# Values from dense token tiles, placed by transfers inside the chip's memory

**Profiler page.** How to read it: one execution, slowest core, us unless ns; L and a number is a source line. 1 busy time by engine, 2 the same in 40 slices (tenths; PEclk the granted TensorE clock), 3 DMA queues, 4 the chain that set the end, 5 groups by cost and what they waited for, 6 DMA issues and landing times. The chain is left out here.

```text
span 641.3 us, 11494 instructions
## 1 busy us (share of the span) xinstructions
PE 572.7 (89%) x4405; PEld 424.3 (66%) x4405; DVE 355.0 (55%) x949; ACT 226.9 (35%) x537; POOL 176.8 (28%) x229
## 2 busy tenths in 40 slices
PE   3299899999999999999999999999999899896680
PEld 2175477776767788767677787767677678685230
DVE  2126676774467763874586555844866756445130
ACT  2203355323266532231484323313744231540130
POOL 5005554323335303222353032032541300100112
PEclk9999989999999999999999999999999999998685
DMA  9490120000100010120100100101900029504100
GB/s 231 104 288 1 38 76 3 1 1 1 39 2 2 2 38 1 50 65 1 39 3 2 38 2 0 40 1 51 374 10 2 2 87 346 169 1 137 52 3 6
DMA packets 23225, 36.94 MB, mean 58 GB/s; under 512 B 2598, under 2 KB 18696, under 8 KB 23167
## 3 DMA queue, kind: packets, MB, share of 16 engines
q1 hardware_dynamic: 20418, 34.19, 17.3%
q10 hardware_dynamic: 1774, 1.49, 0.8%
q0 software_dynamic: 976, 0.47, 0.6%
HBM read 30.99 MB, written 5.59 MB: 57 GB/s over the span
## 5 line engine op out<-in xcount | busy, mean ns | idle before, releaser
L838 PE MATMUL ps<-a2T,glu_area 128*128 128x296 f32 x352 | 89.3, 414 | 2.8 <-ACT a2T L1017 2.8
L838 PEld LDWEIGHTS ps<-a2T,glu_area 128*128 128x128 f32 x352 | 66.3, 190 | 23.0 <-issue 3.0
L861 PE MATMUL ps<-a2T,gate_area 128*128 128x296 f32 x256 | 72.3, 422 | 1.9 <-ACT a2T L1014 1.9
L871 PE MATMUL ps<-gate_area,hid 128*128 128x256 f32 (+1 forms) x320 | 73.1, 383 | 0.0
L1227 POOL TENSOR_TENSOR mix<-mix,share 128x592 f32<-128x592 f32 x32 | 40.1, 1254 | 105.9 <-DVE share L1428 105.9
L871 PEld LDWEIGHTS ps<-gate_area,hid 128*128 128x128 f32 (+1 forms) x320 | 57.1, 182 | 11.5
L733 PE MATMUL ps<-front,hid 128*128 128x256 f32 (+1 forms) x240 | 56.0, 390 | 0.7 <-issue 0.7
L861 PEld LDWEIGHTS ps<-a2T,gate_area 128*128 128x128 f32 x256 | 45.6, 190 | 16.7 <-issue 5.4
L850 PE MATMUL ps<-glu_area,hid 128*128 128x256 f32 (+1 forms) x240 | 54.4, 379 | 0.0
L733 PEld LDWEIGHTS ps<-front,hid 128*128 128x128 f32 (+1 forms) x240 | 44.1, 187 | 11.0 <-issue 2.5
L850 PEld LDWEIGHTS ps<-glu_area,hid 128*128 128x128 f32 (+1 forms) x240 | 43.2, 182 | 11.6 <-issue 4.5
(11 more groups left out here) (187 smaller groups left out, 896.1 us busy)
## 6 DMA issues: line engine op xcount, KB each, us to landing
front<-in_x SPq DMA_DIRECT2D x11, 576.0 KB, 5.7
front<-in_L_ffn_exp_wi SPq DMA_DIRECT2D x3, 1024.0 KB, 11.0
front<-in_L_ffn_exp_wo SPq DMA_DIRECT2D x3, 1024.0 KB, 12.6
mix<-in_L_ffn_exp_wi SPq DMA_DIRECT2D x3, 1024.0 KB, 10.4
mix<-in_L_ffn_exp_wo SPq DMA_DIRECT2D x3, 1024.0 KB, 12.8
glu_area<-in_L_attn_w SPq DMA_DIRECT2D x3, 640.0 KB, 7.3
token_rows<-y SPq DMA_DIRECT2D x3, 528.0 KB, 3.1
gate_area<-in_L_ffn_gate_wi SPq DMA_DIRECT2D x1, 1024.0 KB, 11.3
```

Of the source, the lines that this page charges most:

```text
L838: mm = pe.matmul(bank(kind, g, i)[:, 0:HALF], w[:, k, :], a2T[:, k, n * HALF:(n + 1) * HALF], start=(k == 0), stop=(k == DM - 1))
L861: mm = pe.matmul(bank("gate", g, i)[:, 0:HALF], gwi_s[:, k, f * P:(f + 1) * P], yT[:, k, n * HALF:(n + 1) * HALF], start=(k == 0), stop=(k ...
L871: mm = pe.matmul(bank("logit", g, t)[0:n, 0:D], hidT[:, f, a:a + n], gwo_s[:, f, :], start=(f == 0), stop=(f == FT - 1))
```

**Timings so far.**

| what | value |
| --- | --- |
| time, median of 3 (lowest to highest) | 643.37 us (643.09 to 644.23) |
| the profiled execution: time, span | 643.17 us, 641.3 us |
| TensorE (PE) busy | 572.7 us, 89% |
| VectorE (DVE) busy | 355.0 us, 55% |
| ScalarE (ACT) busy | 226.9 us, 35% |
| GpSimd (POOL) busy | 176.8 us, 28% |
| mean granted TensorE clock | 0.969 |

**Task.**

```python
proj = jnp.einsum('bnf,df->bnd', patches, W) + b
h = jnp.concatenate([cls, proj], axis=1) + pos_enc
...
def attention(x, wq, wk, wv, wo):
    q = (x @ wq).reshape(b, s, N_HEADS, HEAD_DIM)
    k = (x @ wk).reshape(b, s, N_HEADS, HEAD_DIM)
    v = (x @ wv).reshape(b, s, N_HEADS, HEAD_DIM)
    q = apply_rope(q, cos, sin)
    k = apply_rope(k, cos, sin)
    scores = jnp.einsum('bqhd,bkhd->bhqk', q, k) * scale
    scores = jnp.where(mask[None, None], scores, jnp.finfo(scores.dtype).min)
    probs = jax.nn.softmax(scores, axis=-1)
    out = jnp.einsum('bhqk,bkhd->bqhd', probs, v).reshape(b, s, -1)
    return out @ wo
...
h = x + attention(layernorm(x, ln1_g, ln1_b), wq, wk, wv, wo)
out = h + silu(layernorm(h) @ w1) * (layernorm(h) @ w3) @ w2
```

**Change tried.** The values of a group become 5 jobs, one for each dense tile: two products of up to 128 tokens by 256 into half a bank. ScalarE copies each to staging rows, the first 4 tiles into what is the place of the hidden rows 6 and 7 of the gate network, the last into a new tile. SyncE then issues 20 transfers a group from the staging rows to `V`, one for each part of an image within a tile, each counted on one of two semaphores (images 0 to 7, and 8 to 15). The first product with the values of each half waits for its ten transfers, and the gate network's hidden rows from number 6 on wait for all twenty of the group whose attention runs beside them. The first group's jobs stand in a slightly different order, and the 27 padding columns of `a1T` are gone.

```diff
--- before.py
+++ after.py
@@ -129,14 +129,28 @@
 
 
 def values(g):
-    return [("v", g, i) for i in range(PAIRS // 2)]
+    return each_tile("v", g)
+
+
+def image_parts(h):
+
+    for b in range(h * GI // 2, (h + 1) * GI // 2):
+        a = b * SEQ
+        while a < (b + 1) * SEQ:
+            n = min((b + 1) * SEQ, (a // P + 1) * P) - a
+            yield b, a - b * SEQ, a // P, a % P, n
+            a += n
+
+
+PARTS = len(list(image_parts(0)))
+assert PARTS == len(list(image_parts(1)))
 
 
 def head_jobs():
     return (
         each_tile("embed", 0) + [("a1", 0, 0), ("a1", 0, 1), ("a1", 0, 2), ("qk", 0, 0), ("qk", 0, 1), ("qk", 0, 2), ("a1", 0, 3), ("a1", 0, 4)]
-        + [("qkT", 0, 0), ("qk", 0, 3), ("qkT", 0, 1), ("qk", 0, 4), ("qkT", 0, 2), ("v", 0, 0), ("qkT", 0, 3), ("v", 0, 1), ("qkT", 0, 4),
-           ("v", 0, 2), ("v", 0, 3)]
+        + [("qkT", 0, 0), ("qk", 0, 3), ("qkT", 0, 1), ("qk", 0, 4), ("v", 0, 0), ("qkT", 0, 2), ("v", 0, 1), ("v", 0, 2), ("qkT", 0, 3), ("v", 0, 3),
+           ("v", 0, 4), ("qkT", 0, 4)]
     )
 
 
@@ -358,12 +372,12 @@
 
 
         XC = PATCH * SIDE
-        front = Area("front", 2 * XC + 2 * GRID * P + QK_RING * 2 * D + 2 * 2 * D + DM * (GT + PAST) + PK * D + NT * D + DM * 2 * D + DM * D)
+        front = Area("front", 2 * XC + 2 * GRID * P + QK_RING * 2 * D + 2 * 2 * D + DM * GT + PK * D + NT * D + DM * 2 * D + DM * D)
         xin = front.cut(2 * XC).rearrange("p (b n) -> p b n", b=2)
         xp = front.cut(2 * GRID * P).rearrange("p (u w n) -> p u w n", u=2, w=GRID)
         qk = front.cut(QK_RING * 2 * D).rearrange("p (b n) -> p b n", b=QK_RING)
         swapped = front.cut(2 * 2 * D).rearrange("p (b n) -> p b n", b=2)
-        a1T = front.cut(DM * (GT + PAST)).rearrange("p (k n) -> p k n", k=DM)
+        a1T = front.cut(DM * GT).rearrange("p (k n) -> p k n", k=DM)
         WT = front.cut(PK * D).rearrange("p (k n) -> p k n", k=PK)
         table = front.cut(NT * D).rearrange("p (t n) -> p t n", t=NT)
         wqk_s = front.cut(DM * 2 * D).rearrange("p (k n) -> p k n", k=DM)
@@ -401,6 +415,9 @@
         yT = a2T
         hid_area = sb("hid", [P, FT * GT])
         hidT = hid_area[:].rearrange("p (f n) -> p f n", f=FT)
+
+        v_rows = hid_area[:, GLU * GT:GLU * GT + (NT - 1) * D].rearrange("p (t n) -> p t n", t=NT - 1)
+        v_last = sb("v_last", [P, D])
         gT = hidT[:, 0:GLU, :]
         patT = hidT[:, 0:PK, :]
         act_area = Area("act_area", 6 * HALF)
@@ -512,6 +529,7 @@
         y_ready = sem("y_ready")
         qk_ready = sem("qk_ready")
         kx_ready = sem("kx_ready")
+        v_in = [sem(f"values_in{h}") for h in range(2)]
         kT_ready = sem("kT_ready")
         exp_ready = sem("exp_ready")
         share_ready = sem("share_ready")
@@ -639,6 +657,16 @@
                 sp.wait_ge(xp_ready, CH + i - 1)
                 load_pixels(g, c)
 
+            def place_values(g):
+
+                for h in range(2):
+                    for b, first, t, at, n in image_parts(h):
+                        if first == 0 or at == 0:
+                            read_of(sp, "v", g, t)
+                        src = v_rows[at:at + n, t, :] if t < NT - 1 else v_last[at:at + n, :]
+                        row = PITCH * (b % 2) + first
+                        sp.dma_start(V[row:row + n, b // 2, :], src).then_inc(v_in[h], 16)
+
             def store_result(g):
                 all_read(sp, "w2", g, range(NT))
                 store(sp, out, h0[g % 2], g, h2_out)
@@ -648,17 +676,21 @@
                 store(sp, rows, y, g, row_out)
 
             load_next(1, 2)
+            place_values(0)
             load_next(2, 0)
             load_next(2, 1)
             store_result(0)
+            place_values(1)
             load_next(2, 2)
             store_rows(0)
             load_next(3, 0)
             load_next(3, 1)
             store_result(1)
+            place_values(2)
             load_next(3, 2)
             store_rows(1)
             store_result(2)
+            place_values(3)
 
             def load_wi(e):
                 sp.dma_start(ewi[e], exp_wi[e].rearrange("(k p) n -> p k n", p=P)).then_inc(ew_in[e], 16)
@@ -667,7 +699,7 @@
                 sp.dma_start(ewo[e], exp_wo[e].rearrange("(f p) n -> p f n", p=P)).then_inc(ew_in[e], 16)
 
 
-            full_of(sp, "v", LAST, PAIRS // 2 - 1)
+            full_of(sp, "v", LAST, NT - 1)
             all_read(sp, "qkT", LAST, range(NT))
             for e in range(3):
                 load_wi(e)
@@ -751,21 +783,15 @@
                     mm = pe.transpose(bank("qkT", g, t)[:, m * P:m * P + n], qk[0:n, t % QK_RING, m * P:(m + 1) * P], ident[0:n, 0:n])
                 filled(mm, "qkT", g, t)
 
-            def value(g, i):
-
-                vacant_for(pe, "v", g, i)
-                if i == 0:
-                    all_read(pe, "a1", g, range(NT))
-                if g == 0 and i == 0:
+            def value(g, t):
+                a, n = TILES[t]
+                vacant_for(pe, "v", g, t)
+                read_of(pe, "a1", g, t)
+                if g == 0 and t == 0:
                     pe.wait_ge(setup_done, 1)
-                to = bank("v", g, i)
-                for p in range(2):
-                    for k in range(DM):
-                        for j in range(2):
-                            a = (4 * i + 2 * p + j) * SEQ
-                            mm = pe.matmul(to[PITCH * j:PITCH * (j + 1), p * D:(p + 1) * D], a1T[:, k, a:a + PITCH], wv_s[:, k, :],
-                                           start=(k == 0), stop=(k == DM - 1), skip_group_check=True)
-                filled(mm, "v", g, i)
+                for k in range(DM):
+                    mm = pe.matmul(bank("v", g, t)[0:n, 0:D], a1T[:, k, a:a + n], wv_s[:, k, :], start=(k == 0), stop=(k == DM - 1))
+                filled(mm, "v", g, t)
 
             def score(g, i):
                 b = banks.bank("score", g, i)
@@ -799,8 +825,8 @@
             def attend(g, i):
                 pair, j = i // 2, i % 2
                 vacant_for(pe, "out", g, i)
-                if i == 0:
-                    all_read(pe, "v", g, range(PAIRS // 2))
+                if i % PAIRS == 0:
+                    pe.wait_ge(v_in[i // PAIRS], 16 * PARTS * (g + 1))
                 if j == 0:
                     read_of(pe, "turn", g, 2 * pair)
                     read_of(pe, "turn", g, 2 * pair + 1)
@@ -1036,9 +1062,11 @@
                 act.activation(kT[:, :, a:a + n], src[:, DM:2 * DM, 0:n], ACT.Copy).then_inc(kT_ready, 1)
                 emptied(act.activation(qT[:, :, a:a + n], src[:, 0:DM, 0:n], ACT.Copy, scale=float(HD) ** -0.5), "qkT", g, t)
 
-            def value(g, i):
-                full_of(act, "v", g, i)
-                emptied(act.activation(V[:, 2 * i:2 * i + 2, :].rearrange("p a n -> p (a n)"), bank("v", g, i), ACT.Copy), "v", g, i)
+            def value(g, t):
+                n = TILES[t][1]
+                full_of(act, "v", g, t)
+                dst = v_rows[0:n, t, :] if t < NT - 1 else v_last[0:n, :]
+                emptied(act.activation(dst, bank("v", g, t)[0:n, 0:D], ACT.Copy), "v", g, t)
 
             def powers(g, s):
                 read_of(act, "score", g, s)
@@ -1247,7 +1275,6 @@
             pool.memset(zero_rows, 0.0).then_inc(const_ready, 1)
             clear_class_columns(0)
             pool.memset(minus_half[:], -0.5)
-            pool.memset(a1T[:, :, GT:], 0.0)
             pool.memset(qT[:, :, GT:], 0.0)
             pool.memset(selcum[:], 0.0)
             pool.memset(v8[:], 1.0)
@@ -1483,6 +1510,9 @@
 
             def hidden(g, i):
                 n, f = i // FT, i % FT
+                if i == GLU:
+                    for h in range(2):
+                        dve.wait_ge(v_in[h], 16 * PARTS * min(g + 2, GROUPS))
                 read_of(dve, "gate", g, i)
                 dve.scalar_tensor_tensor(hidT[:, f, n * HALF:(n + 1) * HALF], ex[:, i % 3, :], LA, lin[:, i % 3, :], ALU.subtract, ALU.min).then_inc(hid_ready, 1)
```

**Outcome.** Run time went up by 4.1%.

The kernel after takes 669.25 us (median of 4 runs, 668.36 to 670.21) beside 643.80 us before on the same chip (4 runs): 1.0406 times, interval 1.0389 to 1.0422. It is slower by 25.4 us. The profiled execution took 670.06 us with a span of 668.3 us and a mean granted clock of 0.943, beside 0.969 before.

What follows compares the result with a forecast made beforehand. TensorE was taken to set the pace: 8 us saved in groups 1 to 3 plus 2.2 us in the first, about 10.3 us, gave 633.0 us, with 630.0 to 637.5 in 8 of 10 cases.

Steps and rivals of the forecast that it cites:

- What TensorE saves: Value products take 4.6 us a group instead of 7.15, saving 2.6 to 2.7 us each, 8 us for groups 1 to 3.
- the gain of the first group: Scores begin earlier, but TensorE must wait for the eviction of the last queries and keys turn; counted as 2.2 us.
- That TensorE sets the pace there: Around the value products TensorE is 90% busy or more in nearly every slice, so saved work comes off the end.
- Which waits matter: Hidden row 6 waits first for the transfers, with some 3 us to spare; the first product with values comes later.
- When the transfers land: Twenty issues at 0.50 us take 10 us: begun at about 441 us, issued by 451, landed by about 454.
- The strongest way to the other side: If small transfers take 0.9 us each to issue, hidden row 6 waits past 461 us every group: 647 us; slower 0.06.

**Why the prediction was wrong.**

**The cause.** The prediction expected 633.0 us. Each group's values are placed by twenty transfers, twelve of them of 37 rows. They take 27.8 us from the first issue to the last landing, because those of 37 rows run on a single DMA engine. The gate network's hidden row 6 must wait for all of them, as its place is where the values are staged. That wait is 33.0 us over three groups, against a gain of about 9 us, and the kernel goes from 643.8 to 669.25 us. With the staging rows put elsewhere and nothing else eased, it took 634.46 us. With 39 rows in place of 37 in each full transfer, and the wait left where it was, all had landed 16.9 us after the first issue in group 1, the hidden rows waited 0.4 us in all, and it took 634.86 us.

**What TensorE saves: right.** The prediction put the value products at 4.6 us a group instead of 7.15, and the gain of the first group at 2.2 us, 10.3 us in all. They took 4.48 and 4.56 us in groups 1 and 2, the first group gained 1.6, and the kernel with the staging rows elsewhere and the one with 39 rows are 8.8 and 8.4 us faster than the 643.29 us of the kernel before beside them. The mechanism held and its size was a little high, in part by the first group's 2.2.

**That TensorE sets the pace there, so that the saving comes off the end: right where the transfers are in time.** In both of those kernels it did. In the change the wait set the pace, and the saving was lost in it.

**Which waits matter: right.** The prediction named hidden row 6 as the first to wait for the transfers, and left the first products with the values out of it. The trace shows the first, three waits of 11.0, 10.7 and 11.4 us, and with the staging rows elsewhere, the transfers as late as ever, no product with the values waited for one. In the first group that was close: the prediction had the first half landed by 77 us and the second by 81, and they landed at 86.9 and 101.2.

**When the transfers land: the step that failed.** "Begun at about 441 us they are issued by 451 and land by about 454" is 10 us of issues and 3 us more. It took 27.8 us from the first issue until hidden row 6 was written. The 10 us came from the issue of a store of 80 rows, 0.50 us, put on transfers of another shape, and for the 3 us to the landing no row was given. Three things were in the gap, each with its measure:

- An issue costs by the transfer's shape. In the change, where nothing held it, one of 37 rows mostly took 0.56 to 0.61 us, one of 20 rows 0.77, and nearly 0.05 us lies between two. For the twenty of a group that is some 13 to 14 us, an estimate from these and the other shapes' issues. With 39 rows for 37 it is 15.6 us as measured, 0.74 to 0.80 us for most of those.
- The rows that wait for one DMA engine, its backlog, hold up the issues: 20.6 us for twenty in the change, where 35 of 80 issues took over 1 us, up to 1.75. With 39 rows one of 80 did.
- The same backlog puts the last landing 7.2 us after the last issue; it was at most 1.4 us without it. In that tail the queue kept 6.3% of 16 engines busy, one engine's share, at 49 ns a row of 1 KB.

The Trainium skill has the rule behind this, on the page "DMA: Bandwidth & Descriptors", section "Why a DMA increments its semaphore by 16 and not by 1": a transfer issued from SyncE or ScalarE is spread over the largest number of engines, up to 16, that divides the size of the slowest dimension on both sides, so a prime such as 37 gets one. The trace agrees with this rule: one engine's share in the tail, and the cure by 39, which is 13 times 3. An estimate from the page's rule and the 49 ns: of the 592 rows of a group 537 go to the busiest engine, 26.3 us, close to the 27.8 measured with its start. With 39 rows it would be 129, 6.3 us, and then the issues set the end, as measured.

**The strongest way to the other side: the right place, the wrong size.** The prediction said that at 0.9 us an issue hidden row 6 would wait in every group, and gave that 647 us. It had the right wait, but counted a net loss of only 1 to 2 us a group, and it treated the issue as the whole delay. The wait was 11 us a group, against 2.7 us saved there. The chance of 0.06 for this side rested on a price of another shape of transfer.

**What the wait costs further.** 33.0 us of waiting less the 8.8 of gain is 24.2; the kernel lost 25.4. TensorE's granted clock was below full in those stretches: 0.91, 0.86 and 0.87 in the 33 to 39 us from each of the three boundaries, where the kernel before had 1.00. TensorE had stood still before it fell: behind the first boundary it was at work for 3.2 of the 8.4 us to 198.4, and in the 6.6 us after that its granted clock was 0.50, that is, 1.2 GHz. Its busy time is 568.0 us, beside 562.5 for the same work with the staging rows elsewhere. That fits the small rest, but no run separates it.

**What to carry to other kernels.**

Price a transfer by its own shape: the count of partitions decides how many DMA engines share it, and twelve transfers of 37 rows took far longer than twelve of 39. When many small transfers stand between a producer and its reader, price their issues by shape as well, here from 0.51 us (32 rows) to 0.80 (39 rows), and look at which wait lies ahead of the last of them. The wait that hurts may belong to another stage that merely shares the memory: here a free staging place was worth as much as a faster transfer, and each alone turned a loss of 4% into a gain of 1.4%. Transfers of 48 rows, three times 16, were not tried.

**What the runs showed of the hardware that was not expected.**

- What an issue on SyncE costs does not grow with the rows that it moves. Transfers inside the chip's memory with rows of 1 KB, nothing holding them, mostly took 0.51 to 0.56 us for 32 rows, 0.56 to 0.61 for 37, 0.68 to 0.74 for 5, and 0.74 to 0.80 for 39, beside 0.49 for the store of 80 rows just ahead of them. 14 and 15 rows took as long as 39.
- A backlog on one DMA engine also holds up the sequencer that feeds it: with twelve transfers of 37 rows among each group's twenty, 35 of 80 issues took over 1 us, the longest 1.75; with 39 rows in their place one did, at 1.03.
- Cutting into even pieces does not pay by itself. With each part cut into 32 or 16 rows and the rest, 37 well-spread transfers ended 27.9 us after their first issue, the 20 badly spread ones 27.8, and the kernels took 668.87 and 669.25 us.
